# A four-layer decoder on eight cores: first wait of layer 0, the instruction order of layer 1, one weight load and the diagonal of reciprocals of layer 2

## The chip, the cores and the metric

The kernel runs on the 8 cores of one Trainium2 chip. Each core has five engines with instruction streams of their own: TensorE (PE, matmuls and transposes into the PSUM banks), VectorE (DVE), ScalarE (ACT), GpSimd (POOL) and SyncE (SP), which here only starts DMA transfers. The metric is device time in microseconds of one launch, that of the slowest core. Each core works on one sequence of its own with the same program, and no core waits for another.

## The reference

x has 112 rows of 512 numbers per core, ctx has 375 rows of 512. There are twelve sublayers, each `x = x + f(layernorm(x))`: attention, cross attention and ffn in each of layers 0 to 3. Those that the change touches:

```python
# L0_ffn: the weights pass through a four-bit format: block maxima, scales, nearest of 16 values
w1, w2, w3 = nf4_roundtrip(weight1), nf4_roundtrip(weight2), nf4_roundtrip(weight3)
h = silu(x @ w1.T) * (x @ w2.T);  return h @ w3.T
# L1_attn: 16 heads, each the difference of two softmaxes over 112 keys at the same token's heads
att = softmax(einsum('bnqd,bnkd->bnqk', q, k))           # 32 x 32 heads, per token
diff = att[:, :, :H, :H] - lam * att[:, :, H:, H:]
out = einsum('bnah,bhnd->bnad', diff, v)
out = out * rsqrt(mean(out * out) + EPS) * (1.0 - LAM_INIT);  return out @ Wo.T + bo
# L1_xattn: y = Z + (mean of a scan over ctx), then a layernorm with gamma and beta
# L1_ffn: ternary weights and 8-bit activations
s = 1.0 / clip(mean(abs(w)), EPS, None);  w = clip(round(w * s), -1, 1) / s
h = rms_norm(silu(bit_linear(x, w_gate)) * bit_linear(x, w_up));  return bit_linear(h, w_down)
# L2_attn: ordinary attention with rotary tables and biases
# L2_xattn: 16 heads over a compressed kv; softmax over 375 keys, then (attn @ v) @ W_o
# L2_ffn: the sum of 8 factor matrices, x @ sum / sqrt(8) + bias
```

## The kernel before, in words

The engine programs are written out by hand. Each layer is one block in which every engine gets a list of instructions, and the engines meet by semaphores: `wait_ge(s["name"], n)` on the waiting engine, `.then_inc(s["name"])` on the one that is done. So the order of the code is the order on each engine, and an engine that waits holds back all that stands behind it. Weights come into one large pool, `weights`, one `load` at a time through one queue that SP feeds, in the order of the issues. Seven small constants (`ident`, `mhalf`, `ones`, `late`, `eye8`, `early`, `flip`) are issued by ScalarE at the very start, on a queue of their own. A sublayer begins when VectorE has added the sublayer's result to `x` and runs the statistics of `x` for the norm; those twelve moments are the borders of the stages below.

**Layer 0.** The ffn weights are put into the four-bit format all through the layer, in chunks. VectorE finds the largest absolute value of each block of 64 (`block_maxima(n)`, L660), then sets the steps of one chunk after the other (`form`, L639). The first of these, for the first chunk, runs before the constants; the next needs `w1`'s second part. `scale_sums(0)` is a sum over partitions by a matmul with `ones` (L815).

**Layer 1.** Three bodies of work are interleaved. One is the attention, with its 224 small score matmuls (L1084) and 224 small head matmuls (L1095), each in two halves; VectorE and ScalarE gather the head results (L983). One is the `summary` of the cross attention, which depends on ctx alone: generators that are advanced by `next(summary)` (on TensorE the `weighed` matmuls L1213, then L1221 and L1222). One is the ternarization of the three ffn weights, `tern`: sixteenths of absolute sums (`abs_sums` on ScalarE L1341, `abs_sums_dve` on VectorE L1349), a `total` on TensorE (L1359), `means` (L1364), then for each quarter `rounds` (VectorE, L1375), `bounds` (ScalarE, L1384) and `clips` (VectorE, L1390). Numbers 0, 1 and 2 are the gate, up and down weights. In the ffn itself the activations are turned to whole numbers, `q` and `hq`, turned (`L1518`) and multiplied by the down weights (L1526).

**Layer 2.** The attention's first additions on VectorE (L1681) need the small tables `bqkv`, `cos`, `sin` and `bo`, which SP issues at the head of the layer. In the cross attention the 16 heads pass in 8 pairs. For a pair TensorE makes the scores (L2017, L2020), VectorE scales them and takes the maxima (L1945, L1947), ScalarE takes the exponentials with their sums (L2073), VectorE takes the reciprocals of the sums (L1949) and multiplies the identity matrix by them (L1950, `shares`), and TensorE turns the exponentials with that diagonal as the second operand, so that they come out normalized (L2027). ScalarE copies that (L2078), TensorE multiplies by the compressed kv (L153), ScalarE copies again (L2082). At the end `l2x_wo` is needed (L2050). Beside the pairs GpSimd adds up the eight factors of the ffn (L1967, `weights<-weights`), seven additions of 128x2048.

## Time and profile before

| quantity | value |
| --- | --- |
| median of three runs | 583.02 us (583.01 to 583.18) |
| the profiled execution | 580.02 us |
| its spans, cores 0 to 7 | 568.9, 578.1, 575.1, 572.4, 574.5, 578.2, 569.5, 578.1 us |
| TensorE, core 5: busy, share | 458.2 us, 79% |
| VectorE | 317.7 us, 55% |
| ScalarE | 253.3 us, 44% |
| GpSimd | 78.8 us, 14% |

Every core has its own timeline, and the time is that of the one that ends last. A stage is a time from one layer norm's statistics to the next, so the twelve stages of a core add up to its span. The three that differ most from core to core are the first (105.9 to 112.5 us), layer 1 attention (60.5 to 65.5 us) and layer 2 attention (45.3 to 52.7 us). The busy shares are means over stages with different limits; which wait ends last is read in each stage.

### The profile page before, as it was taken

The page shows a single profiled execution, that of the slowest core. Times are in us where ns is not written, and L with a number is a line of the kernel's source. Part 1 is how long each engine was busy: PE and PEld are TensorE (multiplying, and loading weights), DVE is VectorE, ACT ScalarE, POOL GpSimd, SP SyncE. Part 2 cuts the span into 40 slices and gives each one's busy share as a digit, 9 for nine tenths or more (in the row PEclk, how much of TensorE's full clock was granted, in tenths as well). Part 3 has the DMA queues.
Part 4 walks back from the last instruction along what each step waited for, and adds up shares of the span by engine and source line. Part 5 has one row for each costly group of instructions (what it writes and reads, how often), then busy time and mean ns, then how long its engine had stood idle before and what let it go on. Part 6 is the DMA issues. An engine that isn't in the chain of part 4 may idle for free. (4 is left out here: it accounts for less than half of the span.)

```text
span 578.2 us, 7624 instructions; the slowest of 8 cores (568.9 to 578.2 us)
## 1 busy us (share of the span) xinstructions
PE 458.2 (79%) x2895; PEld 277.0 (48%) x2895; DVE 317.7 (55%) x703; ACT 253.3 (44%) x422; POOL 78.8 (14%) x46
## 2 busy tenths in 40 slices
PE   0499999899998976845436966895899969989884
PEld 0054454354447733522223346483577446774752
DVE  2788999989844535587694057236542127240113
ACT  0773593766678613669764013032334001660110
POOL 0211213231100000001040000069500000000000
PEclk9999989999999969558577876797899999999999
DMA  8753000003004069962503999026920099560000
GB/s 243 235 177 117 3 4 1 6 1 149 1 0 177 27 200 342 325 211 92 198 1 129 276 282 330 28 74 207 299 61 1 1 329 341 165 236 1 0 1 16
DMA packets 13125, 76.44 MB, mean 132 GB/s; under 512 B 4545, under 2 KB 5305, under 8 KB 8192
## 3 DMA queue, kind: packets, MB, share of 16 engines
q1 hardware_dynamic: 12254, 75.62, 40.0%
q8 instruction: 23, 0.38, 0.3%
q10 hardware_dynamic: 834, 0.33, 0.3%
q14 instruction: 14, 0.11, 0.1%
HBM read 75.51 MB, written 0.43 MB: 131 GB/s over the span
## 5 line engine op out<-in xcount | busy, mean ns | idle before, releaser
L115 POOL TENSOR_TENSOR row_rstd<-row_rstd,const_mhalf 112x1 f32<-112x1 f32 x12 | 6.6, 549 | 359.3 <-DVE row_rstd L123 359.3
L806 PE MATMUL psum<-weights,l0f_ident 128*128 128x512 bf16 x225 | 52.0, 379 | 0.9 <-DVE weights L639 0.9
L884 ACT ACTIVATE l0f_signs<-weights,l0f_threshold 128x1024 bf16<-128x1024 bf16 (+1 forms) x45 | 45.6, 1098 | 2.0 <-POOL weights L584 2.0
L884 ACT ACTIVATE weights<-weights,l0f_threshold 128x1024 bf16<-128x1024 bf16 x40 | 42.4, 1143 | 4.6 <-POOL weights L584 4.6
L639 DVE TENSOR_SCALAR weights<-weights 128x1024 bf16<-128x1024 bf16 (+1 forms) x115 | 41.6, 426 | 2.7 <-PE psum L806 2.2
L584 POOL TENSOR_TENSOR weights<-weights,l0f_rscale 128x1024 bf16<-128x1024 bf16 (+1 forms) x16 | 29.6, 1847 | 91.0 <-DVE weights L639 61.3
L797 PE MATMUL psum<-l0f_signs,l0f_half_step 128*128 128x512 bf16 x85 | 22.1, 401 | 19.2 <-ACT l0f_signs L884 19.1
L806 PEld LDWEIGHTS psum<-weights,l0f_ident 128*128 128x128 bf16 x225 | 22.0, 98 | 27.7 <-DVE weights L639 1.6
L1967 POOL TENSOR_TENSOR weights<-weights 128x2048 f32<-128x2048 f32 x7 | 31.7, 4526 | 13.0 <-DVE l2a_qk L1940 12.5
L806 PE MATMUL psum<-l0f_steps,l0f_ident 128*128 128x512 bf16 x105 | 26.6, 394 | 3.3 <-DVE l0f_steps L639 3.3
L579 ACT COPY weights<-psum 128x512 bf16<-128x512 bf16 x33 | 25.5, 854 | 7.5 <-PE psum L568 7.5
L2073 ACT ACTIVATE l2a_bqkv<-l2a_bqkv,l2x_mx 112x375 f32<-112x375 f32 x16 | 9.6, 600 | 33.0 <-DVE l2x_mx L1947 33.0
L650 DVE SCALAR_TENSOR_TENSOR weights<-psum,l0f_deq 128x1024 bf16<-128x1024 f32 (+1 forms) x17 | 20.1, 1185 | 6.3 <-PE psum L806 6.3
L153 PE MATMUL psum<-weights,l2a_xnT 128*112 128x512 f32 x40 | 21.2, 688 | 2.1 <-ACT l2a_xnT L1765 0.7
L797 PEld LDWEIGHTS psum<-l0f_signs,l0f_half_step 128*128 128x128 bf16 x85 | 7.9, 100 | 31.0 <-issue 20.0
L1384 ACT ACTIVATE weights<-weights,round_bias 128x2048 bf16<-128x2048 f32 x11 | 22.0, 2001 | 0.8
L2027 PE MATMUL psum<-l2x_shares,l2a_bqkv 112*125 112x112 f32 x96 | 13.8, 298 | 10.0 <-DVE l2x_shares L1950 10.0
L147 PE MATMUL psum<-late,ident 112*112 112x448 bf16 x65 | 15.3, 386 | 6.3 <-PEq L592 2.6
L797 PE MATMUL psum<-weights,l0f_half_step 128*128 128x512 bf16 x80 | 20.3, 405 | 0.0
L639 DVE TENSOR_SCALAR l0f_steps<-weights 128x1024 bf16<-128x1024 bf16 (+1 forms) x55 | 19.8, 419 | 0.1
L660 DVE TENSOR_REDUCE l0f_scale<-weights 128x22 f32<-128x1408 bf16 (+2 forms) x12 | 19.2, 1599 | 0.6 <-PEq L2720 0.6
L2027 PEld LDWEIGHTS psum<-l2x_shares,l2a_bqkv 112*125 112x125 f32 x96 | 12.3, 206 | 14.2 <-DVE l2x_shares L1950 11.4
(485 smaller groups left out, 918.8 us busy)
## 6 DMA issues: line engine op xcount, KB each, us to landing
weights<-in_l2f_factors SPq DMA_DIRECT2D x8, 1024.0 KB, 14.8
weights<-in_l1f_gate SPq DMA_DIRECT2D x2, 2048.0 KB, 14.2
weights<-in_l1f_up SPq DMA_DIRECT2D x1, 4096.0 KB, 28.2
weights<-in_l1f_down SPq DMA_DIRECT2D x1, 4096.0 KB, 26.1
weights<-in_l2x_wo SPq DMA_DIRECT2D x1, 4096.0 KB, 18.6
weights<-in_l3a_wo SPq DMA_DIRECT2D x1, 4096.0 KB, 20.4
weights<-in_l0a_w SPq DMA_DIRECT2D x1, 3104.0 KB, 19.4
weights<-in_l3a_wqu SPq DMA_DIRECT2D x1, 3072.0 KB, 12.6
```

What stands on the lines that cost most here:

```text
L153: ins = pe.matmul(out, lhsT[:, c, :], rhs[:, c, :], start=first and c == 0, stop=last and c == chunks - 1)
L579: act.copy(dst, src).then_inc(s["moved"], 1)
L584: eng.tensor_tensor(raw_blocks[:, at, :], raw_blocks[:, at, :], rscale_blocks[:, at].unsqueeze(2).broadcast_to([P, at.stop - at.start, BLO ...
L639: dve.tensor_scalar(step[made % SLOTS][:, 0:width_of(q)].rearrange("p (k e) -> p k e", e=BLOCK), raw_blocks[:, blocks_of(q), :], least[k], ...
L650: dve.scalar_tensor_tensor(raw_blocks[:, at, :], code_sum[q % 2][:, 0:width_of(q)].rearrange("p (k e) -> p k e", e=BLOCK), LOWEST, deq_blo ...
L660: dve.tensor_reduce(scale_blocks[:, first:last], raw_blocks[:, first:last, :], AXX, ALU.max, apply_absolute_value=True).then_inc(s["scales ...
L797: ins = pe.matmul(code_sum[q % 2][:, c:c + 512], half_step[n][:], sign[(q * len(ACT_STEPS) + n) % SIGN_SLOTS][:, c:c + 512], start=n == 0, ...
L806: ins = pe.matmul(code_sum[q % 2][:, c:c + 512], ident16[:], step[made % SLOTS][:, c:c + 512], start=False, stop=last)
L884: act.activation(sign[made % SIGN_SLOTS][:, 0:width_of(q)], raw_blocks[:, blocks_of(q), :].rearrange("p k e -> p (k e)"), ACT.Sign, bias=t ...
L1384: act.activation(self.place(i, n), self.raw[i][:, self.part(n)], ACT.Relu, bias=self.g.round_bias[:, 1:2]).then_inc(self.s["bounded"], 1)
L1967: pool.tensor_tensor(g.factor[0][:], g.factor[0][:], g.factor[r][:], ALU.add).then_inc(g.factor_added, 1)
L2027: ins = pe.matmul(bank[first + n][0:KC, k * S:(k + 1) * S], sc[:, slots(j - 1).start + n, k * KC:(k + 1) * KC], shares[:, slots(j - 1).sta ...
```

## The change

**Layer 0.** VectorE's first wait is for two constants (`ident`, `mhalf`) and not for three; `ones` joins the late ones, whose wait goes from behind `block_maxima(7)` to ahead of `scale_sums(0)`.

```diff
-            dve.wait_ge(g.loaded, 48)
+            dve.wait_ge(g.loaded, 32)
...
             form(1)
+            dve.wait_ge(g.loaded_late, 80)
             scale_sums(0)
...
             block_maxima(7)
-            dve.wait_ge(g.loaded_late, 64)
...
-                for name in ("ident", "mhalf", "ones"):
+                for name in ("ident", "mhalf"):
                     act.dma_start(held[name][:], d[f"c_{name}"]).then_inc(g.loaded, 16)
-                for name in ("late", "eye8", "early", "flip"):
+                for name in ("ones", "late", "eye8", "early", "flip"):
```

**Layer 1.** Much is written in another order. VectorE does the first half's softmax before the second half's scores, and the addition of `bo`, with its wait, moves behind the squares. The third and fourth quarters are rounded in one go. Two of the down weights' absolute sums go from ScalarE to VectorE, into places where it waits for GpSimd's power. The clips of the gate weights leave the cross attention for a place behind `q`. ScalarE's absolute sums, gathers and bounds change places, and it waits for the end of the attention ahead of the down weights' sums. TensorE gets six extra matmuls that write an unused bank, after `xn`.

```diff
@@ VectorE, attention
-        dve.wait_ge(s["wo_in"], 32)
-        x = g.x[:, 0, :]
-        link(dve.tensor_tensor(x, x, bo[:], ALU.add))
         tern.means(dve, 0)
-        tern.rounds(dve, 0, range(0, 3))
+        tern.rounds(dve, 0, range(0, 4))
...
         dve.tensor_tensor(square, rows, rows, ALU.mult).then_inc(s["square"], 1)
-        tern.rounds(dve, 0, range(3, 4))
         tern.abs_sums_dve(dve, 1, range(6, 8))
+        dve.wait_ge(s["wo_in"], 32)
+        x = g.x[:, 0, :]
+        link(dve.tensor_tensor(x, x, bo[:], ALU.add))
@@ ScalarE, attention
-        tern.abs_sums(act, 0, range(4, 6))
+            if not half:
+                tern.abs_sums(act, 0, range(4, 8))
+                next(summary)
         next(summary)
-        tern.abs_sums(act, 0, range(6, 7))
-        next(summary)
-        tern.abs_sums(act, 0, range(7, 8))
-        tern.abs_sums(act, 1, range(0, 6))
+        tern.abs_sums(act, 1, range(0, 5))
         act.wait_ge(s["heads"], 1)
@@ VectorE, cross attention
-        tern.rounds(dve, 1, range(3, 4))
+        tern.abs_sums_dve(dve, 2, range(6, 7))
...
-        tern.clips(dve, 0, range(4))
@@ VectorE, ffn
+        tern.abs_sums_dve(dve, 2, range(7, 8))
+        dve.wait_ge(s["rstd"], 1)
...
         to_whole(dve, link, xn, sm[:, 1:2], whole_h[:, 0:D], q, s["q"])
+        tern.clips(dve, 0, range(PARTS))
         tern.clips(dve, 1, range(PARTS))
...
-        tern.rounds(dve, 2, range(2, 3))
...
             if n == 0:
-                tern.rounds(dve, 2, range(3, 4))
+                tern.clips(dve, 2, range(0, 2))
+                tern.rounds(dve, 2, range(2, 3))
+        tern.rounds(dve, 2, range(3, 4))
@@ TensorE, ffn
+        pe.wait_ge(s["xn"], 1)
+        keep_clock(pe, g, bank[6], 6)
         pe.wait_ge(s["q"], 1)
...
-            pe.wait_ge(tern_sems["tern"], (3 * PARTS - 2, 3 * PARTS)[k])
             for c in chunks:
+                if c % PARTS == 0:
+                    pe.wait_ge(tern_sems["tern"], 2 * PARTS + c // PARTS + 1)
@@ ScalarE, ffn
-        tern.abs_sums(act, 2, range(0, 6))
+        act.wait_ge(g.l1_sems["attn_y"], 1)
+        tern.abs_sums(act, 2, range(0, 2))
...
-        tern.abs_sums(act, 2, range(6, 8))
+        tern.abs_sums(act, 2, range(2, 6))
...
-        tern.bounds(act, 2, range(2, PARTS))
+            tern.bounds(act, 2, range(2 + n, 3 + n))
```

TensorE in layer 1 attention, before. These rows run from the last two projections (the value projection, L1076, and the score matmuls L1084 of each half) through the matmuls of the summary (L1213 to L1222) to the head matmuls (L1095).

```order
L1076 MATMUL psum<-weights,l1a_xnT 128x512 x2
L1084 MATMUL psum<-l1a_prod 32x32 x56
L1076 MATMUL psum<-weights,l1a_xnT 128x512 x2
L1084 MATMUL psum<-l1a_prod 32x32 x56
L1213 MATMUL psum<-l1s_wcol,ctx_rows 128x1 x12
L1221 MATMUL psum<-weights,l1s_memT 32x512 x4
L1222 MATMUL psum<-weights,l1s_wsum 32x512
L1095 MATMUL psum<-l1a_pool_prod,l1a_prod 32x16 x56
L1359 MATMUL psum<-l1t_asum,const_ones 128x8
L1095 MATMUL psum<-l1a_pool_prod,l1a_prod 32x16 x56
```

And now, where the lines are a few lower.

```order
L1073 MATMUL psum<-weights,l1a_xnT 128x512 x2
L1082 MATMUL psum<-l1a_prod 32x32 x56
L1073 MATMUL psum<-weights,l1a_xnT 128x512 x2
L1210 MATMUL psum<-l1s_wcol,ctx_rows 128x1 x12
L1082 MATMUL psum<-l1a_prod 32x32 x56
L1091 MATMUL psum<-l1a_pool_prod,l1a_prod 32x16 x56
L1218 MATMUL psum<-weights,l1s_memT 32x512 x4
L1219 MATMUL psum<-weights,l1s_wsum 32x512
L1355 MATMUL psum<-l1t_asum,const_ones 128x8
L1091 MATMUL psum<-l1a_pool_prod,l1a_prod 32x16 x56
```

The twelve weighing matmuls stand ahead of the second half's scores, and the first half's head matmuls stand right behind those scores, ahead of the rest of the summary.

**Layer 2.** The load of `l2x_wo`, 4 MB, leaves the end of layer 1. SP before, from the loads of layer 1's end into layer 2, with the first and the last of its head and the first of the loads that wait for the projections:

```order
L98 DMA weights<-in_l2a_wqk 128x4096
L98 DMA weights<-in_l2x_wo 128x8192
L2655 ISA x51
L1572 UNCONDITIONAL_BRANCH
L2141 UNCONDITIONAL_BRANCH
L1666 DMA l2a_bqkv<-in_l2a_bqkv 112x1536
L1667 DMA l2a_cos<-in_c_l2a_cos 112x32
...
L98 DMA weights<-in_l2x_wqr 96x2048
L1920 DMA weights<-in_l2f_factors 128x2048 x4
L2099 DMA l2a_bo<-in_l2f_bias 112x512
```

SP now, at the same places:

```order
L98 DMA weights<-in_l2a_wqk 128x4096
L2661 ISA x51
L1577 UNCONDITIONAL_BRANCH
L2146 UNCONDITIONAL_BRANCH
L1668 DMA l2a_bqkv<-in_l2a_bqkv 112x1536
L1669 DMA l2a_cos<-in_c_l2a_cos 112x32
...
L98 DMA weights<-in_l2x_wqr 96x2048
L1922 DMA weights<-in_l2f_factors 128x2048 x4
L98 DMA weights<-in_l2x_wo 128x8192
L2104 DMA l2a_bo<-in_l2f_bias 112x512
```

`l2x_wo` stood ahead of the small tables of layer 2 attention (`l2a_bqkv` and those behind it) and stands behind `l2x_wqr` and the first four factors. The diagonal goes from one multiplication on VectorE to two activations on ScalarE, whose scale is a column of the reciprocals:

```diff
             dve.wait_ge(s["exps"], j + 1)
-            link(dve.reciprocal(sums[:, ks], sums[:, ks]))
-            dve.tensor_tensor(shares[:, ks, :], g.ident[0:S, 0:S].unsqueeze(1).broadcast_to([S, 2, S]),
-                              sums[:, ks].unsqueeze(2).broadcast_to([S, 2, S]), ALU.mult).then_inc(s["shares"], 1)
+            dve.reciprocal(sums[:, ks], sums[:, ks]).then_inc(s["parts"], 1)
...
+            if j < STAGES:
+                act.wait_ge(s["parts"], j + 1)
+                for k in range(slots(j).start, slots(j).stop):
+                    ins = act.activation(shares[:, k, :], g.ident[0:S, 0:S], ACT.Copy, scale=sums[:, k:k + 1])
+                ins.then_inc(s["shares"], 1)
```

ScalarE before, a pair and the start of the next in the steady part of layer 2 cross attention:

```order
L2073 ACTIVATE l2a_bqkv,l2x_sums<-l2a_bqkv,l2x_mx 112x375 x2
L2078 COPY l2x_pT<-psum 125x672
L2082 COPY l2a_e<-psum 128x224
L2073 ACTIVATE l2a_bqkv,l2x_sums<-l2a_bqkv,l2x_mx 112x375 x2
L2078 COPY l2x_pT<-psum 125x672
```

ScalarE now:

```order
L2073 ACTIVATE l2a_bqkv,l2x_sums<-l2a_bqkv,l2x_mx 112x375 x2
L2078 COPY l2x_pT<-psum 125x672
L2083 ACTIVATE l2x_shares<-const_ident,l2x_sums 112x112 x2
L2087 COPY l2a_e<-psum 128x224
L2073 ACTIVATE l2a_bqkv,l2x_sums<-l2a_bqkv,l2x_mx 112x375 x2
```

Each pair has two more activations, between the copy of the turned exponentials (L2078) and that of the result (L2087, before L2082). The additions of the factors on GpSimd are as they were.

## Rows read from the trace of the kernel before

**Rows 1.** The view of the cores: span and mean granted TensorE clock.

```profile
core 2: 575.1 us, clock 0.899
```

**Rows 2.** Timeline of VectorE, core 2, first stage and the end of layer 0. Columns: start, us, engine, line, operation, out<-in, [idle before <-releaser].

```profile
17.57 0.23 DVE L702 CAST l0f_ident<-const_ident 128x128 bf16<-128x128 f32 x1 [9.38 <-DMA const_ones<-in_c_ones]
...
18.44 1.22 DVE L660 TENSOR_REDUCE l0f_scale<-weights 128x16 f32<-128x1024 bf16 x1
...
204.26 0.69 DVE L758 TENSOR_TENSOR x_rows<-x_rows,psum 112x512 f32<-112x512 f32 x1 [1.02 <-PE psum L846]
```

**Rows 3.** The same of core 6, whose constants came earlier.

```profile
11.79 0.23 DVE L702 CAST l0f_ident<-const_ident 128x128 bf16<-128x128 f32 x1 [2.93 <-DMA const_ones<-in_c_ones]
...
26.72 1.62 DVE L660 TENSOR_REDUCE l0f_scale<-weights 128x22 f32<-128x1408 bf16 x1 [1.60 <-DMA weights<-in_l0f_w]
...
198.65 0.69 DVE L758 TENSOR_TENSOR x_rows<-x_rows,psum 112x512 f32<-112x512 f32 x1 [1.02 <-PE psum L846]
```

**Rows 4.** DMA issue of the second part of w1: KB, us from issue to landing.

```profile
weights<-in_l0f_w SPq DMA_DIRECT2D x1, 1152.0 KB, 9.4
```

**Rows 5.** Timeline of TensorE, core 2, layer 1 attention.

```profile
231.16 0.33 PE L1084 MATMUL psum<-l1a_prod 16*32 16x32 f32 x7 [3.82 <-issue]
...
231.42 5.28 PE L1213 MATMUL psum<-l1s_wcol,ctx_rows 125*128 125x1 f32 x24
...
240.57 1.67 PE L1095 MATMUL psum<-l1a_pool_prod,l1a_prod 32*32 32x16 f32 x106
...
243.02 1.57 PE L1095 MATMUL psum<-l1a_pool_prod,l1a_prod 32*32 32x16 f32 x100
...
248.40 0.40 PE L1095 MATMUL psum<-l1a_pool_prod,l1a_prod 32*32 32x16 f32 x12 [3.80 <-issue]
```

**Rows 6.** Timeline of VectorE, core 2, layer 1 attention.

```profile
248.84 2.81 DVE L983 COPY l1a_oT<-psum 32x112 f32<-32x112 f32 x8 [1.37 <-PE psum L1095]
...
253.39 1.28 DVE L1375 TENSOR_SCALAR weights<-weights,l1t_rmean 128x2048 f32<-128x2048 f32 x1
```

**Rows 7.** Timelines of VectorE, ScalarE and TensorE, core 2, layer 1 ffn.

```profile
274.79 1.89 DVE L1390 TENSOR_SCALAR weights<-weights 128x2048 bf16<-128x2048 bf16 x3
...
304.86 4.11 ACT L1384 ACTIVATE weights<-weights,round_bias 128x2048 bf16<-128x2048 f32 x2
...
309.74 3.31 PE L1526 MATMUL psum<-weights,l1a_pool_prod 128*112 128x512 bf16 x8 [1.54 <-DVE weights L1390]
```

**Rows 8.** Timelines of VectorE, cores 2 and 0, first addition of layer 2 attention.

```profile
329.11 0.69 DVE L1681 TENSOR_TENSOR l2a_qk<-psum,l2a_bqkv 112x512 f32<-112x512 f32 x1 [12.64 <-DMA l2a_bo<-in_l2a_bo]
...
323.85 0.69 DVE L1681 TENSOR_TENSOR l2a_qk<-psum,l2a_bqkv 112x512 f32<-112x512 f32 x1 [10.69 <-DMA l2a_bo<-in_l2a_bo]
```

**Rows 9.** Windows of cores 2 and 0: from:to, length, busy PE, PEld, DVE, ACT, POOL, PEclk, DMA share, GB/s.

```profile
313.88:362.14 48.26, 39.73 (x166) 24.04 (x167) 21.68 (x47) 8.90 (x16) 0.55 (x1) 0.75 0.93 286
310.60:355.90 45.30, 38.18 (x166) 23.15 (x167) 21.68 (x47) 8.91 (x16) 0.55 (x1) 0.77 0.97 289
```

**Rows 10.** Timelines of core 2, layer 2 cross attention; the last is a table load in layer 2 attention.

```profile
388.83 4.72 DVE L1950 TENSOR_TENSOR l2x_shares<-const_ident,l2x_sums 112x224 f32<-112x224 f32 x1
...
393.60 2.86 PE L2027 MATMUL psum<-l2x_shares,l2a_bqkv 112*125 112x112 f32 x12 [6.10 <-DVE l2x_shares L1950]
...
413.99 1.56 PE L2027 MATMUL psum<-l2x_shares,l2a_bqkv 112*125 112x112 f32 x12
...
418.90 1.56 PE L2027 MATMUL psum<-l2x_shares,l2a_bqkv 112*125 112x112 f32 x12
...
412.02 0.35 ACT L2082 COPY l2a_e<-psum 128x224 f32<-128x224 f32 x1 [0.81 <-PE psum L153]
...
375.00 32.15 POOL L1967 TENSOR_TENSOR weights<-weights 128x2048 f32<-128x2048 f32 x7 [11.13 <-DVE l2a_qk L1940]
...
440.48 11.75 PE L2050 MATMUL psum<-weights,l2a_eT 128*112 128x512 f32 x27
...
315.14 1.28 ACT L2189 ACT_TABLE_LOAD   x1 [6.17 <-PEq L1572]
```

33 lines of the change are left out of this document (16 added, 17 removed).

## The prediction

> **What bounds the kernel now.** I read the view of the cores first. Every core runs alone, and the time is that of the last. The profiled execution took 580.02 us with a longest span of 578.2, so 1.8 lie outside the spans, and the median of the runs is 3.0 above it. Three cores end at 578; their waits are longer in stages that the change touches. So I do the whole sum on core 2, 575.1 [rows 1], where these waits are shorter, and ask at the end who is last. Then I read the timelines stage by stage, for what ended last in each. In layer 0 VectorE stands still for 9.38 us before its first cast, because of the constant `ones` [rows 2]. In layer 1 attention TensorE stops for 3.8 us in the midst of runs of tiny matmuls while nothing that the profile knows holds it ("issue") [rows 5]. In layer 2 attention the first addition waits 12.64 us for the small tables behind `l2x_wo` [rows 8]. In layer 2 cross attention the pairs follow each other at 4.91 us of TensorE's own work where nothing disturbs them, and the first ones wait for the diagonal, 6.10 us at the very first [rows 10].
>
> **Layer 0.** The cast can start when VectorE is done with its first chunk, at 17.57 - 9.38 = 8.2. From the cast to the next block maxima it takes 18.44 - 17.57 = 0.9 [rows 2], so these would start at 9.1. But they need the second part of `w1`, SP's third issue some 1.7 into the span, which lands 9.4 later [rows 4]: 11.1. That transfer is the cover that is gone, and it now decides. From 18.44 to 11.1 would be -7.3; the row is that of another core, and I allow 0.9 for a later landing: **-6.4**. Next late is `w2`: core 6 waits 1.60 for it at 26.72 already [rows 3]. That core is the natural trial. Its cast came at 11.79 and the layer's last addition at 198.65, 186.9 later; on core 2 that is 204.26 - 17.57 = 186.7. So an early start was kept to the end of a long layer, wait and all, because TensorE has slack in the second chunk. The new start is 1.6 ahead of core 6 (12.7 by the same 0.9, against 11.1), and if the wait for `w2` grows one for one, that is lost. Bounds -4.8 and -7.3. The moved wait is for small constants that were issued right behind `ones`, and it stands behind block maxima that wait for `w2` beyond 26 us: nothing. If they came later than that, form and scale of the first chunk would slip, up to the 2 us of that slack for nothing.
>
> **Layer 1 attention.** Before, the second half's scores end at 231.5 after one halt, and the second half's heads at 248.8 after another, which came 248.40 - 243.02 = 5.4 after TensorE had entered that run [rows 5]. The halts fall inside runs of like matmuls whose data is all there, so they belong to a place in the stream: I read them as the next piece of instructions not being there in time. The twelve weighings (24 instructions, 5.28) now stand ahead of the scores and fill one halt with work that must be done anyway, and the scores still end near 231.9. But the first half's heads follow at once, 112 tiny ones, and run into the next piece: with 5.4 to 6.6 from entry to arrival they end at 238.5. The rest of the summary, 240.57 - 236.70 = 3.9 before, then ends at 242.5. Behind it ScalarE has a copy and five sums ahead of its gather, where it had them partly in TensorE's halts. By the pace of its bounds (2048 columns in 2.05 [rows 7]) I estimate 1.25 for a sum with its read and 0.6 for the copy, 6.9: gather at 249.4 against 248.84 [rows 6], +0.6. After the squares a rounding of 1.28 no longer stands ahead of the sums [rows 6]; I take 1.0 of it. Sum about -0.4, which I call **0** on core 2. Bounds -5 (no halt left: the gather waits for heads that end 4 to 5 sooner) and +1. Cores on which another halt makes this stage 2 to 5 longer should come near the same length, so they gain that.
>
> The Trainium skill (Runtime: NRT & Kernel Launch, section Instruction fetch mechanics) says that instructions are refilled in 16 KiB blocks of 256 and that the cost of crossing into the next is mostly hidden. The rows of 3.8 do not look hidden. By that rule the halts have another cause, which the new order may well avoid, and this stage would give 5 instead of 0.
>
> **Layer 1 cross attention and ffn.** The clips of the gate weights, 1.89 for three [rows 7] and so 2.5 for four, leave the path of the norm. Behind it only a part is kept, since the down weights' sums on ScalarE end little earlier (six instead of eight, but two of them behind the copy) and then GpSimd's products set the pace: I count 1.0 at the last turned `hq`. After the second copy there is one bound of 4.11 / 2 = 2.05 instead of two, since the other stands between the copies; and four matmuls behind the last clip instead of eight, 3.31 / 2 = 1.65 [rows 7]. Together **-4.7**. Bounds -2.5 (nothing kept ahead, clips or bounds in the way of the copies) and -6.5 (all 2.5 kept). The six clock matmuls lie where TensorE waits for `q`, and cost nothing; even if `q` were there first, they are few.
>
> **Layer 2 attention.** With 4 MB no longer ahead of them the tables land before TensorE has the projections. What that gives is read off core 0: its wait is 10.69 and its stage 45.30, where core 2 has 12.64 and 48.26 [rows 8, 9]. With the wait gone it is TensorE and the other loads that set the stage (DMA share 0.97 on core 0). I take 44.8: **-3.5**. Bounds -2 (the loads are the floor) and -6 (the whole 10.69 was cover for nothing). `l2x_wo` itself goes behind `l2x_wqr` and four factors. The queue moved 286 GB/s here [rows 9]; 4 MB more at the end of the stage stand against 4 MB less at its start, and nothing in this stage waits behind it.
>
> **Layer 2 cross attention.** VectorE's multiplication took 4.72 in the first pair, while GpSimd's additions ran (375.00 to 407.15) [rows 10]. For ScalarE the trace has no such row. The nearest is its copy, 0.35 for 224 columns; one of 112 with a scale read from memory I put at 0.38 and the second, overlapped, at 0.27: 0.65 for a pair, bounds 0.5 and 1.0. The first reciprocal ends at 388.8, so the first turn starts at 389.55 instead of 393.60. From there the period is 418.90 - 413.99 = 4.91. ScalarE's work in a period (375 columns twice, 672 and 224, some 2.3 by the pace above) grows to 3.0 and fits. The fourth turn comes at 389.55 + 3 x 4.91 = 404.3 instead of 413.99: -9.7. In the steady part the diagonal is some 0.3 later than VectorE's, inside TensorE's scores of the next pair. At the last pair there are no scores to hide it: +0.6. Term **-9.1**, bounds -7 (a period above 4.91 while GpSimd runs) and -10.
>
> The Trainium skill (SBUF — State Buffer, section SBUF: two separate sides) says that a VectorE instruction with two inputs in SBUF and a GpSimd instruction shut each other out, and that ScalarE waits for neither. By it 4.72 turns into 0.65 as reckoned; if ScalarE were held up like VectorE, 4.7 would stay and the term would be near 0.
>
> **Sum.** -6.4 + 0 - 4.7 - 3.5 - 9.1 = -23.7 on core 2: 551.4. The three cores at 578 have the same terms and lose the extra of their longer stages, so they come out near 551 too. The longest span is then about 551.4, the profiled execution 553.2, the median 3.0 more, **556**.
>
> **The rivals.**
> - *The halts eat more*, a long one in each half of the heads: +5.4 in layer 1 attention, and with the small end of the ffn's gain up to +7.6: 561 to 564, or 566 with the small end of layer 0 as well. For it: 112 heads follow directly on 112 scores. Against: the stream has nearly the same length. 0.15.
> - *Fewer halts*, or the full gain of the start: -5, 545 to 549. What speaks for it is that the weighings stand where a piece could arrive. 0.11. The skill's rule on fetching would end here.
> - *ScalarE becomes the bound of the pairs.* It would take a switch of tables, 1.28 each [rows 10], two in a pair: 3.0 + 2.6 = 5.6 against 4.91, 0.7 x 8 = +5.5 and up to +15 with what hangs on the first turn: 562 to 571. Against: exponentials and copies take turns already without one. 0.06.
> - *`w2` takes the start of layer 0 back*: +5 to +6.4, 561 to 562. Core 6 speaks against it. 0.04.
> - *Slower: `l2x_wo` is late.* It is needed at 440.48 [rows 10]. It is issued some 20 into layer 2, near 335 before and 320 now, with 4.75 MB in front, and would be needed at 417. To undo the whole gain it must land after 441, 8.75 MB in 121 us: below 72 GB/s. The queue moved 286 in the stage in which it is issued [rows 9]. At 60 GB/s it would land at 466, 49 late, 605. 0.02.
> - *Nothing measurable*, if a wait that the profile doesn't name stood behind each of those removed: 583. 0.02.
>
> **How the numbers follow.** The likeliest case, 549 to 561, has 0.60. The range adds the upper rivals up to 566 and leaves out the lower one: 549 to 566 holds about 0.8. A measurement of this kernel can tell 0.2%, 1.2 us, from no change. Faster by more: 0.96, all cases but the last two. Within: 0.02. Slower: 0.02.
>
> **What the new profile would show.** The cast of layer 0 at 8 to 9 us, and the maxima behind it waiting for `w1`; layer 1 attention near 60 on all cores, with an "issue" gap in the first half's heads; four matmuls behind the last clip of the down weights; the first addition of layer 2 without a wait for `l2a_bo`; turns at a period of 4.9 from the first on, and no wait for the diagonal above 2 us. The prediction is wrong if the cores' first stage is not shorter by 5 on core 2, if the "issue" gaps grow, if a table load stands between the pairs, or if TensorE waits for `l2x_wo` at L2050.

## The result and the profile after

The changed kernel takes 556.85 us (four runs, 556.50 to 572.77) against 583.01 before (580.36 to 583.18). The ratio is 0.9559, with a 95% interval of 0.9525 to 0.9594. In the run of 572.77 four cores had a granted clock of 0.85 to 0.86, and the ratio leaves it out. The prediction was 556, in a range of 549 to 566. So the time was met. The sum behind it was not: two of its terms were off by 3.9 and 1.7 us, in opposite ways, and the core that ends last was not the one of the sum. The profiled execution took 557.17 us. This is the head of its page:

```profile
span 555.4 us, 7642 instructions; the slowest of 8 cores (546.9 to 555.4 us)
## 1 busy us (share of the span) xinstructions
PE 460.8 (83%) x2901; PEld 277.5 (50%) x2901; DVE 308.0 (55%) x697; ACT 255.6 (46%) x434; POOL 76.6 (14%) x46
```

And this is the view of its cores. Core 2, on which the sum was made, ends at 547.1 and not at 551.4; cores 5 and 6 end 6 to 8 us later, at a lower mean clock.

```profile
core 2: 547.1 us, clock 0.907
...
core 5: 555.4 us, clock 0.888
core 6: 553.1 us, clock 0.891
```

The stage lengths of core 2, from one norm's statistics to the next:

| stage of core 2 | before | after | difference | predicted |
| --- | --- | --- | --- | --- |
| layer 0 attention, the first stage | 112.5 | 105.5 | -7.0 | -6.4 |
| layer 1 attention | 60.5 | 60.8 | +0.3 | 0 |
| layer 1 cross attention and ffn | 48.4 | 43.3 | -5.1 | -4.7 |
| layer 2 attention | 48.3 | 40.9 | -7.4 | -3.5 |
| layer 2 cross attention | 93.0 | 85.6 | -7.4 | -9.1 |
| all the rest | 212.5 | 211.0 | -1.5 | 0 |

Of the 1.5 in the last row, 1.7 are in layer 3 attention (67.2, then 65.5), in which nothing was changed; layer 2 ffn is 0.3 longer.

The windows of the last two changed stages (length, then busy PE, PEld, DVE, ACT and POOL, the granted clock, DMA share, GB/s), core 2 and then core 5, are to be read against [rows 9]:

```profile
302.10:342.90 40.80, 34.76 (x166) 22.33 (x167) 21.71 (x46) 8.76 (x16) 0.55 (x1) 0.83 0.96 284
342.90:428.50 85.60, 79.75 (x465) 56.95 (x464) 23.62 (x49) 30.19 (x81) 32.25 (x8) 0.96 0.47 150
...
344.60:433.50 88.90, 83.07 (x466) 58.08 (x465) 23.67 (x51) 30.23 (x81) 32.25 (x8) 0.92 0.46 149
```

In layer 2 attention TensorE's busy time fell from 39.73 to 34.76 with the same 166 matmuls, and the granted clock rose from 0.75 to 0.83. So 5.0 of the 7.4 us are no wait removed; they are the same work, done faster. The other 2.4 are idle time of TensorE that is gone. In the cross attention core 5 has the same matmuls as core 2 (466 and 465 in the records), but they keep it busy for 3.3 us more, at 0.92 instead of 0.96.

**Layer 0.** The first cast, the maxima that now wait for `w1`, and those that wait for `w2`, on core 2 (VectorE; against [rows 2, 3]):

```profile
8.31 0.22 DVE L702 CAST l0f_ident<-const_ident 128x128 bf16<-128x128 f32 x1
...
11.17 1.22 DVE L660 TENSOR_REDUCE l0f_scale<-weights 128x16 f32<-128x1024 bf16 x1 [1.91 <-DMA weights<-in_l0f_w]
...
25.89 1.62 DVE L660 TENSOR_REDUCE l0f_scale<-weights 128x22 f32<-128x1408 bf16 x1 [2.25 <-DMA weights<-in_l0f_w]
```

The cast is at 8.31 and the maxima at 11.17, after a wait of 1.91: the sum said 8.2 and 11.1. The wait for `w2` is 2.25, and little of it can have reached the end of the layer: the maxima are 7.3 earlier than before (18.44), and the stage is 7.0 shorter.

**Layer 1 attention.** TensorE's three halts, and the gather of the heads, which VectorE and ScalarE share, core 2 (against [rows 5, 6]; the last row is ScalarE's gather before):

```profile
224.87 0.59 PE L1082 MATMUL psum<-l1a_prod 16*32 16x32 f32 x28 [2.03 <-issue]
...
233.62 0.41 PE L1091 MATMUL psum<-l1a_pool_prod,l1a_prod 32*32 32x16 f32 x16 [6.86 <-issue]
...
241.84 0.40 PE L1091 MATMUL psum<-l1a_pool_prod,l1a_prod 32*32 32x16 f32 x12 [2.07 <-issue]
...
243.68 2.79 DVE L983 COPY l1a_oT<-psum 32x112 f32<-32x112 f32 x8
...
237.78 0.58 ACT L1245 COPY l1a_prod<-psum 128x512 f32<-128x512 f32 x1 [9.66 <-PE psum L1219]
...
244.40 2.80 ACT L983 COPY l1a_oT<-psum 32x112 f32<-32x112 f32 x8
...
249.93 2.81 ACT L983 COPY l1a_oT<-psum 32x112 f32<-32x112 f32 x8
```

The long one is in the first half's heads, with 16 of 112 left, and ends at 233.62. (A half has 56 matmuls in the code. A matmul in 32 bits makes two rows here, so the 224 of the section on the kernel before are rows.) ScalarE then waits for the rest of the summary until 237.78 and has its five sums in front of its gather, which starts at 244.40 and ends last.

The halts did not get less. On core 2 they were 3.82 and 3.80, together 7.6, and are 2.03, 6.86 and 2.07, together 11.0; on the mean of the eight cores they were 9.3 and are 9.6. So one of the prediction's own signs of being wrong, that the "issue" gaps grow, came true on the core of the sum. Layer 1 attention takes 59.8 to 63.2 on the eight cores (60.5 to 65.5 before), and not about 60 on all.

They fall at the same place on every core: with 31 of 112 score rows left, 16 of the first half's heads and, on six of the eight cores, 12 of the second half's. From the first to the second are 127 matmul rows, from the second to the third 128, each with its row of a weight load. What TensorE waits for is visible in the view of the DMA queues. In the quarter of a microsecond from 229.75 on, the instruction queue shows its one packet of the whole stretch between 223 and 239 us (columns: packets, MB, share):

```profile
q8 instruction: 1, 0.02, 55.9%
```

Such single packets were at 222.5, 229.75 and 239.25, in windows of 0.25 us. Each halt ends 2.4 to 3.9 us after one. Before, they were at 228.75 and 246.0, with halts that ended at 231.16 and 248.40.

**The border of layers 1 and 2.** TensorE and VectorE of core 2, from the down projection into layer 2 attention and its last matmuls:

```profile
296.30 4.94 PE L1530 MATMUL psum<-weights,l1a_pool_prod 128*112 128x512 bf16 x16
...
303.08 2.07 PE L147 MATMUL psum<-late,ident 112*112 112x448 bf16 x10 [1.84 <-PEq L1577]
...
306.24 10.53 PE L153 MATMUL psum<-weights,l2a_xnT 128*112 128x512 f32 x24 [0.71 <-ACT l2a_xnT L1767]
...
310.86 0.69 DVE L1683 TENSOR_TENSOR l2a_qk<-psum,l2a_bqkv 112x512 f32<-112x512 f32 x1 [6.21 <-DMA l2a_bo<-in_l2a_bo]
...
337.10 5.06 PE L153 MATMUL psum<-weights,l2a_xnT 128*112 128x512 f32 x8 [0.71 <-ACT l2a_xnT L1782]
```

The 16 down matmuls are one run. Behind them the ten fillers at the head of layer 2 take 2.07, the 24 projection matmuls 10.53, the output projection 5.06. These are the same lines of the kernel before on the same core:

```profile
314.89 2.90 PE L147 MATMUL psum<-late,ident 112*112 112x448 bf16 x10 [1.84 <-PEq L1572]
...
319.25 12.29 PE L153 MATMUL psum<-weights,l2a_xnT 128*112 128x512 f32 x24 [0.71 <-ACT l2a_xnT L1765]
...
355.12 6.26 PE L153 MATMUL psum<-weights,l2a_xnT 128*112 128x512 f32 x8 [0.71 <-ACT l2a_xnT L1780]
```

They took 2.90, 12.29 and 6.26. The granted clock was 0.69 in the ten fillers (from 314.9 on) and in the first half of the 24 (319.2 to 325.0) before, and is 1.00 in all of them now.

The tables arrive at 310.86, 8.8 into the stage, where they came 15.2 into it. VectorE still waits 6.21 for `l2a_bo`, so the sign "the first addition of layer 2 without a wait for `l2a_bo`" was missed: on four of the eight cores the tables come last (waits of 5.40 to 6.21), on the other four TensorE's first projection (5.35). The stage is as long on both kinds.

**Layer 2 cross attention.** TensorE's first matmuls of the stage, the turns of the first, second, fourth and last pair, and the two activations of a diagonal, core 2 (against [rows 10]); the last row is the last turn of core 3:

```profile
346.60 3.13 PE L153 MATMUL psum<-l2a_xnT,l2x_wdq 128*96 128x112 f32 x16 [0.71 <-ACT l2a_xnT L2055]
...
371.70 1.56 PE L2027 MATMUL psum<-l2x_shares,l2a_bqkv 112*125 112x112 f32 x12 [2.04 <-ACT l2x_shares L2083]
...
375.36 1.56 PE L2027 MATMUL psum<-l2x_shares,l2a_bqkv 112*125 112x112 f32 x12
...
385.19 1.56 PE L2027 MATMUL psum<-l2x_shares,l2a_bqkv 112*125 112x112 f32 x12
...
404.56 2.69 PE L2027 MATMUL psum<-l2x_shares,l2a_bqkv 112*125 112x112 f32 x12 [1.74 <-ACT l2x_shares L2083]
...
379.19 0.67 ACT L2083 ACTIVATE l2x_shares<-const_ident,l2x_sums 112x112 f32<-112x112 f32 x2
...
404.35 1.56 PE L2027 MATMUL psum<-l2x_shares,l2a_bqkv 112*125 112x112 f32 x12 [1.74 <-ACT l2x_shares L2083]
```

ScalarE's pair takes 0.67 (I had said 0.65). The turns follow each other at 4.91 except for the first interval, 3.66, in which there is no earlier pair to multiply. No table load stands between them. At the first pair TensorE waits 2.04 (the prediction had said no wait above 2). At the last it waits 1.74, and then its 12 turns take 2.69 and not 1.56, at a granted clock of 0.55. That is so on seven of the eight cores (2.17 to 2.72). On core 3 the same wait was followed by turns of 1.56 at a clock of 1.00, and there the stage is 82.6.

### The profile page after: what moved, and what is told of

Same layout as the page of the kernel before. It is cut to its first block and busy times, and to the rows that moved or that the text cites. A ratio compares the mean times of both kernels' runs of the same rounds, so it can differ in the third digit from the quotient of the medians.

```text
span 555.4 us, 7642 instructions; the slowest of 8 cores (546.9 to 555.4 us)
## 1 busy us (share of the span) xinstructions
PE 460.8 (83%) x2901; PEld 277.5 (50%) x2901; DVE 308.0 (55%) x697; ACT 255.6 (46%) x434; POOL 76.6 (14%) x46
## 5 line engine op out<-in xcount | busy, mean ns | idle before, releaser
L584 POOL TENSOR_TENSOR weights<-weights,l0f_rscale 128x1024 bf16<-128x1024 bf16 (+1 forms) x16 | 29.5, 1847 | 91.8 <-DVE weights L639 59.5
L797 PE MATMUL psum<-l0f_signs,l0f_half_step 128*128 128x512 bf16 x85 | 23.8, 425 | 10.4 <-ACT l0f_signs L884 10.4
L147 PE MATMUL psum<-late,ident 112*112 112x448 bf16 x71 | 16.9, 389 | 14.8 <-DVE l1a_prod L129 8.1
L147 PEld LDWEIGHTS psum<-late,ident 112*112 112x112 bf16 x71 | 9.6, 142 | 22.9 <-issue 11.1
L806 PEld LDWEIGHTS psum<-l0f_steps,l0f_ident 128*128 128x128 bf16 x105 | 10.6, 103 | 18.9 <-DVE l0f_steps L639 6.3
L1947 DVE SCALAR_TENSOR_TENSOR l2a_bqkv<-psum,l2c_fill 112x375 f32<-112x375 f32 x16 | 8.0, 542 | 20.4 <-PE psum L2020 20.4
## 6 DMA issues: line engine op xcount, KB each, us to landing
weights<-in_l3a_wqu SPq DMA_DIRECT2D x1, 3072.0 KB, 12.6
```

The lines of the kernel that those rows point to most:

```text
L147: pe.matmul(bank[0:S, 0:4 * S], g.ident16[0:S, 0:S], g.late16[:], start=True, stop=True)
L584: eng.tensor_tensor(raw_blocks[:, at, :], raw_blocks[:, at, :], rscale_blocks[:, at].unsqueeze(2).broadcast_to([P, at.stop - at.start, BLO ...
L797: ins = pe.matmul(code_sum[q % 2][:, c:c + 512], half_step[n][:], sign[(q * len(ACT_STEPS) + n) % SIGN_SLOTS][:, c:c + 512], start=n == 0, ...
L806: ins = pe.matmul(code_sum[q % 2][:, c:c + 512], ident16[:], step[made % SLOTS][:, c:c + 512], start=False, stop=last)
```

## The experiments

Four kernels have one part of the change each. They shared a chip and the runs of the kernel before.

```diff
@@ only_l0
-            dve.wait_ge(g.loaded, 48)
+            dve.wait_ge(g.loaded, 32)
@@ only_l1: all of layer 1's edits, l2x_wo still loaded at its end
@@ only_wo
-                load(sp, g, d, "l2x_wo")
...
                 xattn_factors(sp, range(0, 4))
+                load(sp, g, d, "l2x_wo")
@@ only_diag
-            dve.tensor_tensor(shares[:, ks, :], ...
+                    ins = act.activation(shares[:, k, :], g.ident[0:S, 0:S], ACT.Copy, scale=sums[:, k:k + 1])
```

**The start alone.** 

> The layer 0 part of the change alone (first wait for two constants, `ones` among the late ones). If the early start is kept to the end of the layer, the first stage is 5.9 to 7.1 us shorter on cores 1, 2, 5 and 7 kind (those whose `ones` landed late), the ratio is 0.988 to 0.990. If it was the other parts that made the first stage 7 us shorter, or if `w2` takes it back, the first stage is within 2 us of before and the ratio at 0.997 to 1.0. The other stages stay as before.

The first stage took 104.3 to 105.7 on all eight cores; before it was 105.9 to 112.5. The ratio is 0.9936 (0.9899 to 0.9973), less of a gain than expected. The stage gave what the sum said, on those cores whose `ones` had come late. But these are not the same cores in each execution: with the diagonal alone, below, they were cores 0, 2, 3, 4 and 6. On the mean of the eight cores the stage is 4.3 shorter, 0.7% of the time, and this the interval holds. That the last core of a launch is only in part chosen by this wait is my reading; no run shows it.

**Layer 1 alone.** 

> The layer 1 part alone, with the load of l2x_wo still at the end of layer 1. The changed kernel showed layer 1 attention at 59.9 to 63.2, cross attention 7.4 and ffn 36. Theory: the same here, 0 to -3 in the attention and -4.9 in the other two; and layer 2 attention begins with TensorE at a higher clock, as in the changed kernel (its 24 projection matmuls 10.5 instead of 12.3), so that the stage there is a little shorter too. Rival: the higher clock came from the tables' earlier arrival, then the 24 matmuls take 12.3 here. Ratio 0.985 to 0.992 in both.

Ratio 0.9898 (0.9878 to 0.9917). Layer 1 attention 59.5 to 63.0, the other two 7.4 and 35.9 to 36.5. Then the first 24 matmuls of layer 2 and the first addition, on core 2:

```profile
311.56 10.52 PE L153 MATMUL psum<-weights,l2a_xnT 128*112 128x512 f32 x24 [0.71 <-ACT l2a_xnT L1769]
...
326.11 0.69 DVE L1685 TENSOR_TENSOR l2a_qk<-psum,l2a_bqkv 112x512 f32<-112x512 f32 x1 [16.14 <-DMA l2a_bo<-in_l2a_bo]
```

TensorE has the higher clock here too, 10.52, with the load of `l2x_wo` where it was. But VectorE waits 16.14 for the tables. The layer began 6.5 us earlier than before, the load of `l2x_wo` was issued 4.8 earlier (304.15, where it was 308.99), and the tables behind it came only 3.0 earlier (326.11, where it was 329.11). The stage became 50.4 to 54.2, and not a little shorter, as I had expected. So the clock was won by layer 1 and could not be used.

**The moved load alone.** 

> The moved load of l2x_wo alone. I had put -3.5 on it and layer 2 attention came out 7.4 shorter on core 2. Theory 1: the load alone gives 40.9 to 41.5 in that stage, and my floor from core 0 was wrong because its tables still came late. Theory 2: part of the 7.4 belongs to TensorE's clock at the border of the layers, which the end of layer 1 sets; then the stage is 43 to 45 here with the 24 projection matmuls at 12.3, and the rest is missing. Ratio 0.987 by the first, 0.992 by the second.

Ratio 0.9937 (0.9914 to 0.9960). The stage of core 2, the 24 matmuls, and the first addition:

```profile
315.30:360.30 45.00, 39.30 (x166) 24.15 (x167) 21.85 (x47) 8.79 (x16) 0.55 (x1) 0.73 0.96 304
...
320.53 12.43 PE L153 MATMUL psum<-weights,l2a_xnT 128*112 128x512 f32 x24 [0.71 <-ACT l2a_xnT L1763]
...
326.20 0.69 DVE L1679 TENSOR_TENSOR l2a_qk<-psum,l2a_bqkv 112x512 f32<-112x512 f32 x1 [8.31 <-PE psum L153]
```

Seven cores had 44.9 to 45.1, one (core 4) 42.1. The second theory holds. The first addition now waits for TensorE, whose 24 matmuls take 12.43, and my 44.8 for this load alone was the right size. Those matmuls take 12.3 to 12.6 on the seven and 10.53 on core 4. In the trace of before it is 12.3 to 12.7 on seven and 10.53 on core 4; in the changed kernel and with layer 1 alone it is 10.52 or 10.53 on all eight.

**The diagonal alone.** 

> The diagonal on ScalarE alone. Theory: layer 2 cross attention 84 to 86 instead of 93.0, pairs at a period of 4.91 from the first on, ratio 0.984 to 0.988; the last pair waits 1.7 instead of 1.2 and TensorE's clock may fall there as it did in the changed kernel. Rival: the gain is the clock's or another part's, then under 4 us.

Ratio 0.9861 (0.9838 to 0.9885). The stage took 82.6 to 88.8, most often 85.6 to 85.8, as in the changed kernel, and the last pair waited 1.74 on all cores. On seven cores 23.9 us followed from the last turn to the end of the stage, on the one with 82.6 it was 22.3.

The four ratios multiply to 0.9637. The changed kernel has 0.9559, which is 4.5 us less. That is only just clear of the intervals, which together I estimate at 3.7 us either way. Its like is seen in layer 2 attention, which gives it only to both parts together: 45.0 with the moved load, 50 to 54 with layer 1, 40.9 with both.

**What sets the clock at the border.** The moved load alone, and fillers into TensorE's gap before the last eight down matmuls:

```diff
+            if k:
+                keep_clock(pe, g, bank[6], 5)
             pe.wait_ge(tern_sems["tern"], (3 * PARTS - 2, 3 * PARTS)[k])
```

> The kernel before with the moved load of l2x_wo, and five filler matmuls in the 1.5 us in which TensorE waits for the last clip of the down weights. Theory: what the layer 1 part gave to layer 2 attention is TensorE's clock at the border; with the last eight down matmuls no longer after a gap, the first 24 projection matmuls of layer 2 take 10.5 us and not 12.3 on most cores, and the stage is 41 to 42 instead of 45.0 (the load alone). Rival: the clock comes from elsewhere in layer 1 (fewer idle us in the whole ffn), then they take 12.3 and the stage is 45.

The five fillers, the ten at the head of layer 2 less the last down matmuls between them, and the 24 projections; first core 2 and then core 0, where the fillers ended before the clip and a gap of 0.72 stayed:

```profile
304.93 1.86 PE L147 MATMUL psum<-late,ident 112*112 112x448 bf16 x5
...
310.44 2.07 PE L147 MATMUL psum<-late,ident 112*112 112x448 bf16 x10 [1.84 <-PEq L1574]
...
313.61 10.52 PE L153 MATMUL psum<-weights,l2a_xnT 128*112 128x512 f32 x24 [0.71 <-ACT l2a_xnT L1765]
...
309.98 1.93 PE L1528 MATMUL psum<-weights,l1a_pool_prod 128*112 128x512 bf16 x8 [0.72 <-DVE weights L1390]
...
318.07 12.33 PE L153 MATMUL psum<-weights,l2a_xnT 128*112 128x512 f32 x24 [0.71 <-ACT l2a_xnT L1765]
```

On core 2 the projections take 10.52, on core 0 12.33. Six of the eight cores took 10.5 to 11.1, one 11.3, and core 0 12.3; without the fillers seven of eight had the long time. The stages were 42.1 to 43.6, and 44.9 on core 0. So work in that gap brings the clock on nearly all cores, and the rest of layer 1 is not needed for it. It is not the length of the gap alone. Core 5 had 1.26 of it left and took 10.6, and core 4 of the kernel before had the whole 1.54 and still took 10.53: its clock was 0.51 in the last down matmuls and 1.00 in the ten fillers behind them. What decides it on a core stays open.

I had expected stages of 41 to 42. The last eight matmuls of the stage took 6.1 to 6.5 here, as on most cores before, and not the 5.06 of the changed kernel's first profile. In the other runs of the changed kernel's variants on this chip they mostly are slow too, and the stage is 42.2 to 43.9. So these 1.2 us do not belong to the border. And they are no gain: where the last eight took 5.0 to 5.6, in the traces of before, after and the four parts, the first 16 matmuls of the next stage took 2.7 to 3.1; where they took 5.9 or more, these took 1.75. The higher clock at the end of one stage was paid for at the start of the next.

**Are the halts borders of the instruction stream?** Twenty score matmuls more, ahead of them:

```diff
-            for j in range(TH):
+            for j in ([0, 1, 2, 3, 4] if half == 0 else []) + list(range(TH)):
```

> The changed kernel with the first five tokens' score matmuls of the first half written twice: 20 more matmuls, 40 more instructions in TensorE's stream ahead of the halts, the same values. Theory: the halts are borders in the instruction stream, so each comes 20 matmuls earlier: after 61 of 112 in the second half's scores (81 in the changed kernel), after 76 of 112 in the first half's heads (96), after 80 of 112 in the second half's heads (100), and layer 1 attention changes by under 1 us. Rival: the halts belong to the data, the tiles or the time; then they stay after 81, 96 and 100.

```profile
225.77 1.17 PE L1082 MATMUL psum<-l1a_prod 16*32 16x32 f32 x69 [1.43 <-issue]
...
232.66 0.95 PE L1091 MATMUL psum<-l1a_pool_prod,l1a_prod 32*32 32x16 f32 x56 [4.99 <-issue]
...
240.38 0.93 PE L1091 MATMUL psum<-l1a_pool_prod,l1a_prod 32*32 32x16 f32 x52 [1.57 <-issue]
```

The numbers at the end are what was left of 112. The halts stand after 41 (69 and 2 left), 56 and 60, where they stood after 81, 96 and 100. All three moved by 40, on every core that shows them. I had expected 20: a matmul in 32 bits counts twice in these rows, and 20 written ones are 40. With that the halts come earlier by exactly as many as are put ahead, and they do not stay with the data, the tiles or the time. The stage was 60.0 to 63.2.

**What makes a piece late?** The weight queue made empty around the first two halts:

```diff
-                load(sp, g, d, "l1f_up")
...
                 sp.wait_ge(attn_sems["diff"], 2)
+                load(sp, g, d, "l1f_up")
                 load(sp, g, d, "l1f_down")
```

> The changed kernel with the up weights' load (4 MB) issued only after the second half's differences, ahead of the down weights, so that the weight queue is empty for some 10 us around TensorE's first two halts. In the changed kernel the single packet of the instruction queue is seen 2 to 3 us before each halt ends, and halts ended 224.87, 233.62 and 241.84 on core 2, with the DMA engines at a share near 1.0. Theory: a piece of instructions waits behind weight packets, so with the queue empty the first two halts shrink from 2.0 and 6.9 us to under 1 and under 4. Rival: the time from asking to having is the fetch's own; then both stay within 1 us of that, on the mean of the cores. The stage may be longer as a whole, since the up weights' sums come later.

```profile
223.04 1.72 PE L1082 MATMUL psum<-l1a_prod 16*32 16x32 f32 x112
...
227.68 0.41 PE L1091 MATMUL psum<-l1a_pool_prod,l1a_prod 32*32 32x16 f32 x16 [0.85 <-issue]
...
232.24 1.69 PE L1091 MATMUL psum<-l1a_pool_prod,l1a_prod 32*32 32x16 f32 x112
```

The queue was empty as meant. These are the 4 us from 224 on, here and then in the changed kernel, with the DMA share and GB/s at the end:

```profile
224.00:228.00 4.00, 2.56 (x170) 2.32 (x160) 3.22 (x7) 2.51 (x6) 0.00 (x0) 0.50 0.02 4
...
224.00:228.00 4.00, 1.90 (x127) 1.79 (x128) 2.00 (x4) 1.39 (x4) 0.00 (x0) 0.50 1.01 336
```

On core 2 the second half's scores run through, the halt in the first half's heads is 0.85 where it was 6.86, and the third is gone. Over the eight cores the first halt is 0.3 on the mean (1.9 in the changed kernel), the second 1.1 (6.8). Both are below what I had put down. The stage as a whole is 66.8 to 70.3, 6 to 7 longer, since ScalarE's sums wait 14.68 for the up weights. So the halts stand at fixed places in the stream, and their length is the price of a full weight queue.

**The last pair on VectorE**, in the changed kernel:

```diff
+            if j < STAGES - 1:
+                dve.reciprocal(sums[:, ks], sums[:, ks]).then_inc(s["parts"], 1)
+            else:
+                link(dve.reciprocal(sums[:, ks], sums[:, ks]))
+                dve.tensor_tensor(shares[:, ks, :], ... ALU.mult).then_inc(s["shares"], 1)
```

> The changed kernel with the last pair's diagonal alone back on VectorE, where GpSimd has long finished. In the changed kernel TensorE waits 1.74 there and then works 1.6 us slower through the next matmuls; with VectorE before it waited 1.20 and did not slow down. Theory: the wait is 1.2 again, the clock does not fall, and layer 2 cross attention is 83 to 84 instead of 85.6: ratio to the kernel before 0.951 to 0.954. Rival: the fall of the clock is not tied to that wait; then only 0.5 us is won, 85.1.

The last turn on core 2:

```profile
407.38 1.56 PE L2032 MATMUL psum<-l2x_shares,l2a_bqkv 112*125 112x112 f32 x12 [1.19 <-DVE l2x_shares L1955]
```

The wait is 1.19, the turns take 1.56, and the stage is 83.6 on all eight cores. The run with the twenty score matmuls, on the same chip, had 82.6 to 88.8, most often 85.7. From the last turn to the end it is 22.3 here on all eight, and 23.9 there on seven. Over four runs with a wait of 1.74 (the changed kernel, the diagonal alone, the twenty matmuls and the late load) it was 23.9 or more on 29 of 32 cores and 22.3 on three. So the clock's fall is tied to that wait, though not on every core. The ratio, 0.9527 (0.9470 to 0.9584), includes the changed kernel's. So the 2 us in the stage are shown, and their worth in the whole time is not.

**Without the fillers in the ffn**, `keep_clock(pe, g, bank[6], 6)` left out. 

> The changed kernel without the six filler matmuls of the layer 1 ffn. I had put nothing on them. Theory: the clock at the border of the layers is made by the unbroken run of 16 down matmuls, so without the fillers the first 24 projection matmuls of layer 2 still take 10.5 to 11.0, and the ffn stays within 0.5 us of 36. Rival: the fillers carry the clock through the gate matmuls, then the ffn is 1 us or more longer.

The ffn took 36.2 to 36.5 on all cores, against 35.9 to 36.4, so in the ffn the fillers give a few tenths at most. The 24 projections of layer 2 took 10.5 to 11.3 on six cores and 12.85 on cores 0 and 1. The changed kernel on the same chip had 10.7 to 11.5 on all eight. So the run of 16 brings the clock without the fillers on most cores; whether they have a part in it on the other two, one profile can't tell.

**Without GpSimd's additions**, in the kernel before. 

> The kernel before with GpSimd's seven additions of factors cut to one column each (the sum of the factors is left out, so that the ffn of layer 2 gets the first factor alone). Theory: VectorE's multiplication for the diagonal was held by those additions, so all eight now take 0.39 and layer 2 cross attention is 83 to 84 instead of 93.0, as short as with the diagonal on ScalarE and the last pair on VectorE (83.6). Rival: the long ones belong to the first pairs themselves or to the transfers of factors; then some still take over 1 us.

```profile
L1950 DVE TENSOR_TENSOR l2x_shares<-const_ident,l2x_sums x8: 391/393/394, 391.2 to 429.1; 112x224 f32<-112x224 f32 x8
...
355.80:439.10 83.30, 78.20 (x465) 54.42 (x464) 26.78 (x57) 25.64 (x65) 9.39 (x8) 0.98 0.35 115
```

The row has the shortest, the median and the longest of the eight: 391, 393 and 394 ns on core 2, where the longest was 4,719. Over all eight cores 60 of the 64 products took 0.39 and three 0.44 to 0.65. One, the second of core 0, took 1.38, and this theory does not explain it. The stage is 83.4 on core 5 (the window shown) and 81.9 to 83.6 on the cores of its half of the chip. In the other half it is 82.9 and 82.0 on cores 0 and 1, and 95.7 and 97.0 on cores 2 and 3, with all products at 0.39 but turns of 1.84 where the others have 1.56: a lower clock. It was the additions that held VectorE.

**A version with three edits more**: the last pair on VectorE, the rest of the summary ahead of the heads, and the down weights' load behind the small loads of the cross attention.

```diff
+        next(summary)
         pe.wait_ge(s["turned"], 3)
...
-                next(summary)
                 tern.total(pe, 0)
...
-                sp.wait_ge(attn_sems["diff"], 2)
-                load(sp, g, d, "l1f_down")
                 sp.wait_ge(attn_sems["heads"], 1)
                 xattn_sync(sp)
                 ffn_sync(sp)
+                load(sp, g, d, "l1f_down")
```

> The changed kernel with three edits: the last pair's diagonal on VectorE; in layer 1 the rest of the summary (L1218, L1219) ahead of the first half's heads; and the down weights' load behind the small loads of the cross attention, so that the weight queue is empty at TensorE's third halt. Theory (pieces of instructions come at fixed times behind weight packets, and ScalarE's sums wait for the summary): layer 1 attention 57 to 59 instead of 60 to 63, the third halt under 1 us; layer 2 cross attention 83.6; together 3 to 5 us under the changed kernel, ratio 0.946 to 0.951. Rival: the down weights' sums in the ffn then wait for the load, and the ffn gives 2 us or more back, ratio 0.952 or above.

> The changed kernel again, on the same chip as the next ones. Ratio to the kernel before 0.953 to 0.959.

The last two halts, the gather and the last turn, on core 6:

```profile
231.43 0.60 PE L1092 MATMUL psum<-l1a_pool_prod,l1a_prod 32*32 32x16 f32 x26 [1.77 <-issue]
...
236.53 0.40 PE L1092 MATMUL psum<-l1a_pool_prod,l1a_prod 32*32 32x16 f32 x12 [2.47 <-issue]
...
237.98 2.08 DVE L983 COPY l1a_oT<-psum 32x112 f32<-32x112 f32 x6
...
397.43 1.56 PE L2031 MATMUL psum<-l2x_shares,l2a_bqkv 112*125 112x112 f32 x12 [1.19 <-DVE l2x_shares L1954]
```

Layer 1 attention took 54.4 to 59.8, and 60.2 to 62.7 in the changed kernel beside it. Core 6 is the one with the shortest halt in the first half's heads, 1.77; on the mean of the cores this halt is 3.1, where the changed kernel beside it has 6.6. VectorE's gather on core 6 is at 237.98, 40.3 after the norm, where it was 46.3. The third halt did not fall under 1 us everywhere: 0.8 to 2.5 on the eight cores. On the mean of the cores the stage is 3.8 shorter. Cross attention and ffn together took 43.3 to 46.0, against 43.3 to 43.8, so up to 2.2 was given back on one core. In time this stays open. The chip of these four runs granted TensorE less clock in most executions of the changed kernel and its variants: the changed kernel had a mean under 0.87 on 30 of 48 cores, the kernel before on 15 of 88. The changed kernel itself had a ratio of 0.9828 (0.9727 to 0.9929) there, where I had expected 0.953 to 0.959, with layer 2 cross attention at 97.8 to 99.1 on all its cores. So its gain was 26 us on the first chip and about 10 on this one, with 4 to 16 by the interval. No ratio could be had for the new version. Its executions took 562.3 to 575.3, those of the changed kernel 573.3 to 580.1. It is likely faster; that it is, isn't measured.

## Why the prediction was right, and where it was not

- **The start of layer 0** (-6.4, measured -7.0). Right, with its mechanism: the cast at 8.3, then `w1` at 11.2, then `w2`, whose longer wait was hardly felt downstream.
- **Layer 1 attention** (0, measured +0.3). The mechanism was right, the size of the halt was not: a halt in the first half's heads, then the rest of the summary, then ScalarE's five sums in front of the gather. I had 5.4 to 6.6 from the entry into the run to the piece's arrival; it was 233.62 - 225.31 = 8.3. There is a slip in the sum as well: it sets ScalarE's new gather against VectorE's old one, 248.84, but ScalarE's was at 249.93. By its own 249.4 the gather would have come 0.5 earlier, and the stage would have been 1.5 shorter. It came 46.4 into the stage where it had been 45.0, 1.5 later, and what follows it got 1.2 shorter, where I had 1.0. So the 0 was near because the slip and the halt, too short in the sum, went opposite ways. That cores with one more halt would come near 60 was wrong: core 1 went from 60.5 to 63.2. The Trainium skill (Runtime: NRT & Kernel Launch, section Instruction fetch mechanics) has blocks of 256 instructions and says that the crossing is mostly hidden. Here it is hidden where the weight queue is empty (0.3 and 1.1 us with the late load) and not where it is full (1.9 and 6.8).
- **Layer 1 cross attention and ffn** (-4.7, measured -5.1). Right. At the last turned `hq` 0.8 was kept, where I had 1.0. Behind it 4.3 were gained, where I had 3.7: four matmuls stand behind the last clip, as said, but all 16 are one run of 4.94, where two runs of eight took 3.66 and 3.31 at the lower clock.
- **Layer 2 attention** (-3.5, measured -7.4). The term of the load was right by itself: 45.0 in the run with the load alone, where I had 44.8. What failed is the step "with the wait gone it is TensorE and the other loads that set the stage". Its 44.8 was read off core 0, and so with TensorE's 24 matmuls at 12.5 us (12.3 on core 2). That was a mixed clock, and the layer 1 part, which closed the gap before the last down matmuls, raised it. The trace of before had the other value as well, 10.53 on core 4; the sum did not use it. The 24 matmuls gave 1.8, the head of the layer 1.2, the last eight 1.2: 4.2. The first two, 3.0, are the clock at the border: two parts of the change that I had summed as apart act on each other. The last 1.2 came back as a cost of 1.4 in the next stage.
- **Layer 2 cross attention** (-9.1, measured -7.4). The first turn was due 4.05 earlier and was 2.70, as TensorE began the stage at the lower clock: its first 16 matmuls took 3.13 and not 1.75, at a granted clock of 0.53. From the first turn to the fourth I had three periods of 4.91; the first is 3.66, a gain of 1.25 that I had missed. The last diagonal cost 0.54, as said. And behind it the clock fell, 1.63 more, after a wait of 1.74 where 1.20 had not done so. That clock, 1.4 at the start and 1.6 at the end, is the missing cost; the run with the last pair on VectorE gets the 1.6 back, and 0.5 of the wait.
- **Who is last.** I had 551.4 for the longest span. Core 2 came out at 547.1, and the longest at 555.4: core 5, with 3.2 more in layer 2 cross attention, 3.1 more in layer 3 cross attention, both at a lower clock with the same matmuls, and 1.9 more in layer 1 attention. So the longest span was 4.0 longer than the sum had it. The sum then added 1.8 for what lies outside the spans, which was right, and 3.0 because the kernel before had been that much slower in its other runs than in the profiled one. The changed kernel's median is 0.3 below its profiled run. These 3.3 too many took up most of the 4.0 too few, and made the 556 as good as it was. That is luck, and no skill of the sum.
- **The rivals.** That the halts eat more, a long one in each half of the heads (0.15): one of 6.86 came in the first half and one of 2.07 in the second, and the second cost nothing, since ScalarE's gather started after the heads' end at 242.2. That ScalarE bounds the pairs: no load of a table stands there, and the period is 4.91. That `l2x_wo` is late: issued at 319.06, and TensorE's matmuls with it start at 413.85 without a wait.
- **VectorE beside GpSimd.** The run without the additions has products of 0.39 where 4.72 had stood, and ScalarE's pair takes 0.67 beside the additions. The Trainium skill (SBUF — State Buffer, section SBUF: two separate sides) says that a VectorE instruction with two inputs in SBUF and a GpSimd instruction shut each other out, and that ScalarE waits for neither. These runs agree.

## What to carry to other kernels

Price a stage's matmuls at the clock they may get once the change is in, not at the clock of the trace: look what TensorE does just before a border, and whether the change closes or opens a gap there. Then sum the matmuls on both sides of the border, as a higher clock on one side can be paid for on the other. Cut a change in its parts and multiply the ratios; what is missing to the whole is what the parts do to each other. In a run of hundreds of tiny matmuls look for an "issue" gap, and for the instruction queue's single packet some microseconds before its end; a full weight queue makes it long.
